# A gated two-layer block on eight cores: Toeplitz batches of one, two and five blocks, and another order of the feed-forward, norm and head work

## The chip, the cores and the metric

The kernel runs on the 8 cores of one Trainium2 chip. Each core computes one batch element and exchanges nothing with the others. The metric is the device time in microseconds of the slowest core; a lower number is better. Engine names in the rows: PE is TensorE's matmul, PEld its weight load, DVE is VectorE, ACT is ScalarE, POOL is GpSimd, SP is SyncE, which issues all DMAs here.

## The reference, cut to what matters

For each batch element, with x and the context of 128 x 256 floats:

```python
x = x + tanh(g_xattn[0]) * ssm_attention(ctx, ctx, layernorm(x), ssm_kernel, D, head_dim=8)
x = x + tanh(g_ffn[0])   * ternary_ffn(layernorm(x), w1, w3, w2)
x = x + tanh(g_xattn[1]) * attention(layernorm(x), ctx, Wq, Wk, Wv)     # 32 heads of 8, RMS norm on q and k
x = x + tanh(g_ffn[1])   * moe(layernorm(x))      # 16 experts, 4 per token, and a shared one

# ssm_attention: per head, kv[i, j, t] = k[i, t] v[j, t]
#   y = causal convolution of kv with ssm_kernel over t
#   out[j, t] = sum over i of (y + kv * D[head])[i, j, t] * q[i, t]
# ternary_ffn: (silu(x @ q(w1)) * (x @ q(w3))) @ q(w2)
#   q(w) = clip(round(w / s), -1, 1) * s   with   s = mean(abs(w))
```

## The kernel before

The program is one straight line per engine, written out by hand: every engine has its own list of instructions, and semaphores alone tie them. So the order in the code is the order on each queue, and an instruction that waits holds everything behind it on its engine. SP issues all loads at the start; they land in the order of issue.

**Stage 1, the Toeplitz stage.** The convolution and the product with q are turned into matmuls over 8 blocks of 32 time steps. `mix` (L839) multiplies the normalized x by the context keys of a block and leaves the products in PSUM; block b has 256 - 32 b columns in each of 4 groups. DVE multiplies them by the Toeplitz values `toe` and writes `tapped` (L571). `gather` (L845) multiplies `tapped` by the context values and sums all blocks in one bank. PSUM doesn't hold all products of `mix`, so the blocks go in three parts, set by `PART`: blocks 0 and 1, then 2 to 4, then 5 to 7. A part may only overwrite banks that DVE has read. The term with D goes its own way: POOL forms `qk` (L374), PE multiplies it by a block-diagonal matrix of D (L872), ACT scales it (L416), POOL multiplies it by the context (L380) and adds x (L382). DVE then makes x1 (L630) and the centered xc (L566). `keep_warm` (L831) is a matmul of ones whose result nobody reads.

**Stage 2, the feed-forward layer.** Each of w1, w3 and w2 is loaded in two halves. ACT sums the magnitudes (L420), PE adds them over the partitions (`weight_sums`, L854), DVE makes thresholds (L602, L603) and two masks per half: `above` (L608) is 1 where the weight is over half the mean, `below` (L612) is -1 where it is under minus half the mean. PE multiplies by each mask by itself, for a high and a low part of x (`xh`, `xl`), at L898: 32 matmuls. The result goes through Silu (ACT, L435), the product g (DVE, L672), six transposes (L923), and again a high and a low part (`gh_f` ACT L444, `gl_f` DVE L678). w2 is quantized another way: ACT scales and rounds (L440), DVE clamps (L623), ACT takes the offset away (L450). Then 12 matmuls (L932), and DVE forms x2 (L693).

**Stage 3, the second attention.** The key projection (L891) runs behind the transposes of g. ACT squares it (L453) and copies it (L454). DVE sums the squares by head (L686) and works out the reciprocal root with a guess and a polynomial (L655 to L665); part of this chain stands ahead of x2 on DVE's queue. Query projection (L943), the same norm for q (L709 to L665), queries (L736), scores (L977), exp (ACT L488), values (L990) follow. The result is turned back in three groups of heads (`turned`, L997), whose places in PSUM are `OV_AT`, and divided (L746, L748).

**Stage 4, the experts.** Eight pairs of experts and the shared expert (c = 8) in a software pipeline on PE: `up` (L1033), `transposes` (L1047), `down` (L1057), with copies of ACT (L503, L519), Silu (L509) and products of DVE (L781, L791) in between.

## Time and profile before

| | |
|---|---|
| median of 3 runs | 84.51 us (84.5 to 85.63) |
| profiled execution, its own time | 84.31 us |
| its span on the slowest core (core 7) | 82.5 us (cores: 81.7 to 82.5) |
| granted TensorE clock, all cores | 1.000 |
| PE busy | 72.7 us (88%) |
| DVE busy | 41.6 us (50%) |
| ACT busy | 40.3 us (49%) |
| POOL busy | 8.1 us (10%) |

The span runs from the first to the last instruction of a core, in microseconds from the start of that core; 1.8 us of the execution's time lie outside it. Line numbers in the rows are those of the kernel before. A busy share is a mean over stages with different limits; what ends each stage is read from the chain of waits.

### The profile page before, as it was taken

How to read it: one execution, taken by the hardware profiler on the slowest of the kernel's cores; microseconds unless marked ns; L12 is line 12 of the kernel's file. 1: busy time of each engine (PE TensorE's matmuls, PEld its weight loads, DVE VectorE, ACT ScalarE, POOL GpSimd, SP SyncE). 2: the span in 40 equal slices, each digit the busy share in tenths (PEclk: the TensorE clock that was granted, in tenths of full speed). 3: DMA queues.
4: the chain of work that ended last, by engine and by line, in shares of the span. 5: the costliest groups of instructions: out<-in, count | busy, mean ns of one | idle time of the engine just before them, and what ended most of it. 6: DMA issues, size and time to landing. Idle time of an engine off the chain costs nothing.

```text
span 82.5 us, 1453 instructions; the slowest of 8 cores (81.7 to 82.5 us)
## 1 busy us (share of the span) xinstructions
PE 72.7 (88%) x529; PEld 56.5 (68%) x529; DVE 41.6 (50%) x133; ACT 40.3 (49%) x90; POOL 8.1 (10%) x25
## 2 busy tenths in 40 slices
PE   4997969999887696789997999999999999998960
PEld 4986648999667584665566566667777776796830
DVE  0515966999393897995356368432405041340020
ACT  6437159474689616549790325553342424164100
POOL 6074035040000003000000200000000000000000
DMA  1879989999999999999998100000000000000001
GB/s 27 161 183 310 274 242 279 365 319 338 320 329 363 325 327 338 339 342 308 338 316 336 75 0 0 0 0 0 0 0 8 0 0 0 0 0 0 0 0 64
DMA packets 3462, 13.67 MB, mean 166 GB/s; under 512 B 384, under 2 KB 1024, under 8 KB 2688
## 3 DMA queue, kind: packets, MB, share of 16 engines
q1 hardware_dynamic: 3456, 13.58, 51.8%
q8 instruction: 4, 0.07, 0.3%
q14 instruction: 2, 0.02, 0.0%
HBM read 13.45 MB, written 0.13 MB: 165 GB/s over the span
## 4 chain that ended last, share of the span: by engine, by line
PE 73%; DVE 14%; ACT 5%; issue 3%; DVEq 0%; ACTq 0%
PE ps L1033 25%; PE ps L1057 13%; PE ps L831 10%; PE ps L898 5%; PE ps L990 4%; PE ps L839 3%; PE ps L845 3%; PE ps L1047 3%; PE ps L977 2%; ACT tern L450 2%; DVE queries L736 2%; DVE tapped L571 1%; PE ps L854 1%; PE ps L943 1%; ACT gh_f L444 1%
## 5 line engine op out<-in xcount | busy, mean ns | idle before, releaser
L1033 PE MATMUL ps<-wpair,xr 128*128 128x352 f32 (+1 forms) x64 | 20.1, 462 | 0.2 <-DVE xr L764 0.2
L1033 PEld LDWEIGHTS ps<-wpair,xr 128*128 128x128 f32 x64 | 11.7, 190 | 5.9 <-DVE xr L764 0.3
L831 PE MATMUL ps<-ones 128*128 128x128 f32 x76 | 12.4, 315 | 1.7 <-DVE ones L574 1.1
L831 PEld LDWEIGHTS ps<-ones 128*128 128x128 f32 x76 | 11.1, 225 | 2.1 <-DVE ones L574 1.1
L1057 PE MATMUL ps<-wpair,gt 128*128 128x256 f32 x44 | 10.9, 381 | 0.2 <-ACT gt L519 0.2
L519 ACT COPY gt<-ps 128x384 f32<-128x384 f32 (+1 forms) x8 | 3.5, 453 | 13.3 <-PE ps L1047 13.3
L1057 PEld LDWEIGHTS ps<-wpair,gt 128*128 128x128 f32 x44 | 8.2, 190 | 2.3 <-ACT gt L519 0.5
L791 DVE TENSOR_TENSOR gg<-sg,prob 128x352 f32<-128x352 f32 x8 | 4.2, 525 | 10.6 <-ACT sg L509 10.4
L571 DVE TENSOR_TENSOR tapped<-ps,toe 128x512 f32<-128x512 f32 (+6 forms) x11 | 5.7, 584 | 3.1 <-PE ps L839 3.1
L781 DVE TENSOR_TENSOR pr<-ps,s 128x352 f32<-128x352 f32 x8 | 4.2, 525 | 5.3 <-PE ps L1033 5.2
L509 ACT ACTIVATE sg<-pr,rs3sq 128x352 f32<-128x352 f32 x8 | 4.7, 590 | 2.6 <-DVE pr L781 2.6
L488 ACT ACTIVATE pexp<-ps 128x512 f32<-128x512 f32 x8 | 4.5, 598 | 1.6 <-PE ps L977 1.4
L503 ACT COPY s<-ps 128x352 f32<-128x352 f32 x8 | 3.6, 450 | 2.5 <-PE ps L1033 2.5
L420 ACT ACTIVATE tern<-wf 128x682 fp32r<-128x682 f32 (+1 forms) x6 | 4.7, 784 | 0.0
L839 PE MATMUL ps<-xc,keys 32*128 32x256 f32 (+7 forms) x64 | 3.4, 352 | 0.7 <-ACT skip L416 0.7
L839 PEld LDWEIGHTS ps<-xc,keys 32*128 32x128 f32 x64 | 2.9, 217 | 1.5 <-DVE tapped L571 1.1
L369 POOL TENSOR_TENSOR rstd<-var,nhalf 128x1 f32<-128x1 f32 x3 | 2.1, 690 | 17.3 <-DVE var L766 13.8
L1047 PE MATMUL ps<-pk,gg 128*128 128x128 f32 x22 | 3.5, 273 | 0.0
L990 PE MATMUL ps<-pexp,vz 128*32 128x128 f32 x64 | 3.4, 284 | 0.0
L1047 PEld LDWEIGHTS ps<-pk,gg 128*128 128x128 f32 x22 | 2.8, 141 | 0.9 <-issue 0.2
L817 DVE SCALAR_TENSOR_TENSOR x<-ps,tgate,x 128x256 f32<-128x256 f32 x1 | 0.5, 483 | 5.5 <-PE ps L1057 5.5
L977 PE MATMUL ps<-queries,kT 64*128 64x256 f32 x16 | 2.8, 368 | 0.4 <-DVE queries L736 0.4
(163 smaller groups left out, 108.2 us busy)
## 6 DMA issues: line engine op xcount, KB each, us to landing
wpair<-in_pairs SPq DMA_DIRECT2D x6, 1088.0 KB, 24.1
wf<-in_w SPq DMA_DIRECT2D x4, 341.0 KB, 7.4
wpair<-in_pairs SPq DMA_DIRECT2D x1, 976.0 KB, 14.0
wpair<-in_pairs SPq DMA_DIRECT2D x1, 960.0 KB, 23.8
wf<-in_w SPq DMA_DIRECT2D x2, 384.0 KB, 9.5
ctxp<-in_wkv SPq DMA_DIRECT2D x1, 640.0 KB, 11.6
wshared<-in_shared SPq DMA_DIRECT2D x1, 608.0 KB, 31.9
toe<-in_ssm SPq DMA_DIRECT2D x2, 256.0 KB, 4.5
```

The lines of the kernel that those rows point to most:

```text
L420: nc.scalar.activation(tern[w][:, half_of(w, h)], wraw_f[w][:, half_of(w, h)], ACT.Abs, accum_out=asum[:, w, h:h + 1]).then_inc(abs_done, 1)
L488: nc.scalar.activation(pexp[p % PBUF], score_banks(p), ACT.Exp, scale=float(AD) ** -0.5).then_inc(exp_done, 1)
L509: nc.scalar.activation(sg[c % 2], pr[c % 2], ACT.Silu, scale=rs3sq).then_inc(sg_done, 1)
L571: nc.vector.tensor_tensor(tapped[:, g0:g1, OFF[b]:OFF[b] + SPAN[b]], ps[:, bank + g0:bank + g1, at:at + SPAN[b]], toe[:, g0:g1, 0:SPAN[b]] ...
L781: nc.vector.tensor_tensor(pr[c % 2], hbank(c, 1)[:, 0:C2], s1[c % 2], ALU.mult).then_inc(pr_done, 1)
L831: nc.tensor.matmul(ps[:, bank, 0:cols].rearrange("p (r n) -> p r n", n=P), ones, ones.unsqueeze(1).broadcast_to([P, cols // P, P]), start= ...
L839: last = nc.tensor.matmul(ps[:, PART_BANK[part] + i, at:at + SPAN[b]], keys[rows, b].rearrange("p a s -> p (a s)"), xc[0][rows, SB * b:D], ...
L977: last = nc.tensor.matmul(score_banks(p)[:, r], kT[tile, p, :], queries[tile, p], start=True, stop=True, tile_position=(2 * 32 * r, 0), sk ...
L990: last = nc.tensor.matmul(pv_at[p // VS][32 * c:32 * (c + 1)], vz[:, 4 * p + c, :], pexp[p % PBUF][:, c // 2, c % 2, :], start=p % VS == 0 ...
L1033: last = nc.tensor.matmul(hbank(c, w)[:, 0:b.shape[-1]], a, b, start=n == 0, stop=n == len(terms[w]) - 1)
L1047: last = nc.tensor.transpose(gbank(c)[:, j * P:(j + 1) * P], src[:, at:at + P], ident)
L1057: last = nc.tensor.matmul(moe_acc, a, b, start=c == 0 and n == 0, stop=c == STEPS - 1 and n == len(terms) - 1, skip_group_check=True)
```

## The change

**Toeplitz stage.** `PART` becomes blocks 0, then 1 and 2, then 3 to 7. The whole path of D over `qk` and `skip` is gone (one matmul, one ACT instruction, three POOL instructions). Instead POOL builds a small tile `diag` (128 x 128) from two new pieces that come along with the context load, and adds it to the 32 first columns of each group of `toe`, in place, in two instructions of 64 columns. DVE waits for these additions instead of for the loads of `toe`, and multiplies in another order. The pack load shrinks from 278 to 146 columns and is issued behind both halves of w1; the context load grows from 260 to 300 columns.

**Feed-forward layer.** The sums of w3 are taken ahead of the first up matmul, those of w2 between w1's and w3's. The second half of w3 gets one combined mask (`both`: `below`, then one scalar_tensor_tensor that adds `above` to it), so w3 takes 12 matmuls in place of 16. The first half of w2 gets the two masks `above` and `below` from DVE, ahead of and behind g; only its second half still goes through round, clamp and offset. The down matmuls become 18 in place of 12, sorted by what they need. `fscale` is made early.

**Norms.** The key projection is laid around the transposes of g, ACT squares it between the two high parts, and of the key norm only the sum, the scale and the guess still stand ahead of x2 on DVE. The variance of x2 comes from a Square with accumulation on ACT instead of bn_stats on DVE.

**Heads and experts.** `OV_AT` moves to banks 7 and 6, which scores have left by then; `turned(0)` moves behind piece 5 and `turned(1)` behind piece 6, and DVE takes a group ahead of dividing the one before. In the experts, the transposes of pair 6 go ahead of the shared expert's `up`, and ACT's copy of pair 6 ahead of its copy for the shared expert.

The diff, cut to its core:

```diff
-PART = [0, 2, 5, NSB]
+PART = [0, 1, 3, NSB]
...
-        OV_AT = ((5, 2), (4, 2), (4, 3))
+        OV_AT = ((7, 0), (6, 0), (4, 2))
...
-            pool.wait_ge(xc_ready, 1)
             pool.wait_ge(s_ctx, 16)
-            nc.gpsimd.tensor_tensor(qk, xc[0], cnat, ALU.mult).then_inc(qk_ready, 1)
+            nc.gpsimd.tensor_tensor(diag, same_place.unsqueeze(1).broadcast_to([P, GROUPS, SB]),
+                                    d_head.unsqueeze(2).broadcast_to([P, GROUPS, SB]), ALU.mult).then_inc(diag_built, 1)
+            pool.wait_ge(diag_built, 1)
+            for i in range(2):
+                pool.wait_ge(s_toe[i], 16)
+                near = toe[:, 2 * i:2 * i + 2, 0:SB]
+                nc.gpsimd.tensor_tensor(near, near, diag[:, 2 * i:2 * i + 2], ALU.add).then_inc(diag_added, 1)
...
+                if i == 0:
+                    act.wait_ge(kproj_done, 2)
+                    nc.scalar.activation(ksq, ps[:, KV_BANK, 0:D], ACT.Square).then_inc(k_squared, 1)
+
+            act.wait_ge(clamped, 1)
+            nc.scalar.activation(tern[2][:, c], wraw_f[2][:, c], ACT.Identity, bias=round_down).then_inc(tern2_ready, 1)
             nc.scalar.copy(kraw, ps[:, KV_BANK, 0:D]).then_inc(k_taken, 1)
             nc.scalar.activation(warm, tgate[:, 0:1], ACT.Exp)
             act.wait_ge(xcT_done, 2)
             nc.scalar.copy(xr2[:, 0, :], ps[:, LN2_BANKS[0], 0:P]).then_inc(xr2_act, 1)
+            act.wait_ge(xc_ready, 3)
+            nc.scalar.activation(xsq, xc[2], ACT.Square, accum_out=ssq).then_inc(ssq_done, 1)
...
+                if c == SHARED:
+                    third(c - 2)
                 if c < STEPS:
                     first(c)
-                if c >= 2:
+                if c >= 2 and c != SHARED:
                     third(c - 2)
...
-            dve.wait_ge(s_toe[0], 16)
+            dve.wait_ge(diag_added, 1)
             dve.wait_ge(mixed_done, 1)
             toeplitz(0, 0, 2)
-            toeplitz(1, 0, 2)
-            dve.wait_ge(s_toe[1], 16)
-            toeplitz(0, 2, 4)
-            toeplitz(1, 2, 4)
             dve.wait_ge(mixed_done, 2)
-            toeplitz(2, 0, 4)
-            toeplitz(3, 0, 4)
-            toeplitz(4, 0, 1)
-            toeplitz(4, 1, 4)
+            for b in range(PART[1], PART[2]):
+                toeplitz(b, 0, 2)
+            dve.wait_ge(diag_added, 2)
+            for b in range(PART[2]):
+                toeplitz(b, 2, 4)
...
+            def both(w, h):
+                c = half_of(w, h)
+                below(w, h)
+                dve.wait_ge(below_done, 2 * w + h + 1)
+                nc.vector.scalar_tensor_tensor(tern[w][:, c], wraw_f[w][:, c], half_mean[:, w:w + 1], lower[w][:, c].bitcast(F32),
+                                               ALU.is_gt, ALU.add).then_inc(above_done, 1)
...
+            above(1, 0)
+            below(1, 0)
+            both(1, 1)
...
+            dve.wait_ge(asum_done, 3)
+            nc.vector.reciprocal(inv2, ps[:, SUM_BANK, 2:3])
+            thresholds(2)
+            dve.wait_ge(fs_ready, 1)
+            nc.vector.tensor_scalar(fscale, fs_a, half_mean[:, 2:3], 4.0, ALU.mult, ALU.mult).then_inc(fs_ready, 1)
+            above(2, 0)
...
-            clamp2(0)
-            clamp2(1)
+            below(2, 0)
+            clamp2()
...
+            dve.wait_ge(k_squared, 1)
             link(nc.vector.tensor_reduce(nss[0], ksq.rearrange("p (h d) -> p h d", d=AD), AX.X, ALU.add))
+            link(nc.vector.tensor_scalar(nrv[0], nss[0], 1.0 / AD, RMS_EPS, ALU.mult, ALU.add))
             link(guess(0))
-            square_guess(0)
+            dve.wait_ge(fs_ready, 2)
             dve.wait_ge(down_done, 1)
-            dve.wait_ge(fs_ready, 2)
             link(nc.vector.scalar_tensor_tensor(x2, ffn_acc, fscale, x1, ALU.mult, ALU.add, accum_out=xsum[1]))
             center(2, x2)
+            square_guess(0)
...
-            attended(0).then_inc(att_ready, 1)
             taken(1)
-            attended(1).then_inc(att_ready, 1)
+            attended(0)
             taken(2)
-            dve.wait_ge(att_ready, 2)
+            attended(1)
             link(attended(2))
...
+            pe.wait_ge(toeplitz_done, 1)
+            keep_warm(PART_BANK[2], 5)
             pe.wait_ge(toeplitz_done, 4)
+            mix(2)
             pe.wait_ge(vals_ready, 1)
             gather(0)
-            gather(1)
-            pe.wait_ge(qk_ready, 1)
-            pe.wait_ge(s_pack, 16)
-            nc.tensor.matmul(ps[:, SKIP_BANK, D:2 * D], d_block, qk, start=True, stop=True, skip_group_check=True).then_inc(skip_done, 1)
-            pe.wait_ge(toeplitz_done, 7)
-            pe.wait_ge(skip_taken, 1)
-            mix(2)
-            pe.wait_ge(toeplitz_done, 8)
+            pe.wait_ge(toeplitz_done, 6)
             for b in range(PART[1], PART[2]):
                 gather(b)
             for b in range(PART[2], NSB):
...
+            weight_sums(1)
...
+            weight_sums(2)
+            pe.wait_ge(above_done, 3)
+            up_part(1, 0, xh1, t3, first=True)
+            up_part(1, 0, xl1, t3)
+            pe.wait_ge(below_done, 3)
+            up_part(1, 0, xh1, n3)
+            up_part(1, 0, xl1, n3)
+            pe.wait_ge(above_done, 4)
+            up_part(1, 1, xh1, t3)
+            up_part(1, 1, xl1, t3, final=True)
...
+            pe.wait_ge(s_wkv, 16)
             for i in range(2):
+                nc.tensor.matmul(ps[:, KV_BANK, 0:D], ctoken[:, i, :], wkv[:, i, 0:D], start=i == 0,
+                                 stop=i == KD - 1).then_inc(kproj_done, 1)
                 pe.wait_ge(g_ready, i + 1)
...
+            pe.wait_ge(gh_done, 1)
+            pe.wait_ge(above_done, 5)
+            down_part(0, gh_f, t2, first=True)
+            pe.wait_ge(below_done, 5)
+            down_part(0, gh_f, n2)
+            pe.wait_ge(gl_done, 1)
+            down_part(0, gl_f, t2)
+            down_part(0, gl_f, n2)
+            pe.wait_ge(gh_done, 2)
+            pe.wait_ge(tern2_ready, 1)
+            down_part(1, gh_f, t2)
+            pe.wait_ge(gl_done, 2)
+            down_part(1, gl_f, t2, final=True).then_inc(down_done, 1)
+            keep_warm(3, 4)
...
-                if p == VS + 1:
-                    turned(0)
-                elif p == 2 * VS:
-                    turned(1)
+                if p >= 2 * VS - 1 and p + 1 < PIECES_A:
+                    turned(p - 2 * VS + 1)
...
             for i in range(STEPS):
+                if i == SHARED:
+                    transposes(SHARED - 2)
                 up(i)
                 if i >= 3:
                     down(i - 3)
-                if i >= 2:
+                if 2 <= i < SHARED:
                     transposes(i - 2)
```

On PE, in the Toeplitz stage, before (xc_65 is the normalized x; L839 is `mix`, L845 `gather`, L831 `keep_warm`, L872 the matmul for D):

```order
L831 MATMUL ps<-ones 128x128 x9
L839 MATMUL ps<-xc_65,keys 128x256 x4
L839 MATMUL ps<-xc_65,keys 128x224 x4
L839 MATMUL ps<-xc_65,keys 128x192 x4
L839 MATMUL ps<-xc_65,keys 128x160 x4
L839 MATMUL ps<-xc_65,keys 128x128 x4
L831 MATMUL ps<-ones 128x128 x4
L845 MATMUL ps<-tapped,vals 32x256 x4
L845 MATMUL ps<-tapped,vals 32x224 x4
L872 MATMUL ps<-qk,pk 128x256
L839 MATMUL ps<-xc_65,keys 128x96 x4
L839 MATMUL ps<-xc_65,keys 128x64 x4
```

And now (L825 is `mix`, L831 `gather`, L817 `keep_warm`):

```order
L817 MATMUL ps<-ones 128x128 x9
L825 MATMUL ps<-xc_65,keys 128x256 x4
L825 MATMUL ps<-xc_65,keys 128x224 x4
L825 MATMUL ps<-xc_65,keys 128x192 x4
L817 MATMUL ps<-ones 128x128 x5
L825 MATMUL ps<-xc_65,keys 128x160 x4
L825 MATMUL ps<-xc_65,keys 128x128 x4
L825 MATMUL ps<-xc_65,keys 128x96 x4
L825 MATMUL ps<-xc_65,keys 128x64 x4
L825 MATMUL ps<-xc_65,keys 128x32 x4
L831 MATMUL ps<-tapped,vals 32x256 x4
```

Every `mix` now stands ahead of every `gather`; before, two blocks were gathered and D's matmul done ahead of the last three.

On DVE, around x2, before (g, gl_f, then the key norm nss, nrv, nry, nrt, then x_62, which is x2):

```order
L672 TENSOR_TENSOR g<-ps,sil 128x298
L623 TENSOR_SCALAR wf_159<-wf_159 128x768 x2
L678 TENSOR_TENSOR gl_f<-ps,gh_f 128x384 x2
L683 TENSOR_SCALAR fscale<-fs_a,half_mean 128x1
L686 TENSOR_REDUCE nss_109<-ksq 128x32
L687 TENSOR_SCALAR nrv_111<-nss_109 128x32
L655 TENSOR_SCALAR nry_113<-nrv_111 128x32
L659 TENSOR_TENSOR nrt_115<-nry_113 128x32
L660 TENSOR_SCALAR nry_113<-nry_113 128x32
L661 TENSOR_TENSOR nrv_111<-nrt_115,nrv_111 128x32
L693 SCALAR_TENSOR_TENSOR x_62,xsum_100<-ps,fscale,x_61 128x256
```

And now, from the last instruction ahead of g on:

```order
L596 TENSOR_SCALAR tern_161<-wf_158,half_mean 128x768
L666 TENSOR_TENSOR g<-ps,sil 128x384
L666 TENSOR_TENSOR g<-ps,sil 128x298
L600 TENSOR_SCALAR lower_151<-wf_158,neg_half 128x768
L613 TENSOR_SCALAR wf_158<-wf_158 128x768
L672 TENSOR_TENSOR gl_f<-ps,gh_f 128x384 x2
L676 TENSOR_REDUCE nss_107<-ksq 128x32
L677 TENSOR_SCALAR nrv_109<-nss_107 128x32
L649 TENSOR_SCALAR nry_111<-nrv_109 128x32
L681 SCALAR_TENSOR_TENSOR x_62,xsum_98<-ps,fscale,x_61 128x256
```

Three steps of the key norm have left the place ahead of x2, and a mask of w2 stands ahead of g.

On PE, at the end of the experts, before (L1033 `up`, L1057 `down`, L1047 `transposes`):

```order
L1033 MATMUL ps<-wshared,xr_90 128x176 x4
L1057 MATMUL ps<-wpair_139,gt_172 128x256 x3
L1047 MATMUL ps<-pk,gg 128x128 x6
L1057 MATMUL ps<-wpair_140,gt_171 128x256 x3
L1047 MATMUL ps<-pk,gg_s 128x128 x2
```

And now:

```order
L1047 MATMUL ps<-pk,gg 128x128 x6
L1033 MATMUL ps<-wshared,xr_90 128x176 x4
L1057 MATMUL ps<-wpair_137,gt_171 128x256 x3
L1047 MATMUL ps<-pk,gg 128x128 x3
L1057 MATMUL ps<-wpair_138,gt_170 128x256 x3
L1047 MATMUL ps<-pk,gg_s 128x128 x2
```

Three of the six transposes, those of pair 6, have moved ahead of the shared expert's four up matmuls.

## Rows read from the trace of the kernel before

**Rows 1.** The page, part 4: shares of the span in the chain that ended last

```profile
PE 73%; DVE 14%; ACT 5%; issue 3%; DVEq 0%; ACTq 0%
```

**Rows 2.** Chain of waits, Toeplitz stage: start us, length us, what

```profile
5.27 1.66 PE ps L839 x16
...
10.45 0.64 PE ps L872 x2
...
11.18 0.48 ACT skip L416
...
11.79 0.87 PE ps L839 x24
```

**Rows 3.** Timeline of the same stage: start, length, engine, line, out<-in, [idle before <-releaser]

```profile
4.57 0.41 DVE L583 TENSOR_SCALAR xc<-x,mv,rstd 128x256 f32<-128x256 f32 x1 [0.45 <-POOL rstd L369]
5.06 0.72 POOL L374 TENSOR_TENSOR qk<-xc,ctxm 128x256 f32<-128x256 f32 x1 [0.53 <-DVE xc L583]
7.03 4.61 DVE L571 TENSOR_TENSOR tapped<-ps,toe 128x512 f32<-128x512 f32 x8 [2.04 <-PE ps L839]
12.72 1.09 DVE L571 TENSOR_TENSOR tapped<-ps,toe 128x384 f32<-128x384 f32 x3 [1.09 <-PE ps L839]
14.20 0.48 DVE L630 SCALAR_TENSOR_TENSOR x<-ps,tgate,x0p 128x256 f32<-128x256 f32 x1 [0.31 <-PE ps L845]
```

**Rows 4.** The tile toe: its two loads' issue (first and last start), and issue to landing

```profile
L327 SPq DMA_DIRECT2D toe<-in_ssm x2: 422/426/429, 1.6 to 2.6; - x2
...
DMA to landing us min/median/max: 4.3/4.5/4.7
```

**Rows 5.** Groups of instructions by shape: count | busy us, mean ns of one | idle

```profile
L571 DVE TENSOR_TENSOR tapped<-ps,toe 128x512 f32<-128x512 f32 x2 | 1.4, 686 | 2.0 <-PE ps L839 2.0
...
L571 DVE TENSOR_TENSOR tapped<-ps,toe 128x768 f32<-128x768 f32 x1 | 0.9, 946 | 0.0
...
L608 DVE TENSOR_SCALAR tern<-wf,half_mean 128x682 fp32r<-128x682 f32 x4 | 2.3, 572 | 0.1
```

**Rows 6.** Chain of waits, up matmuls and weight sums of the feed-forward layer

```profile
16.33 1.31 PE ps L898 x8
...
17.98 2.64 PE ps L898 x16
20.62 0.34 PE ps L854 x4
```

**Rows 7.** Timeline: the scale factor behind the masks, then g

```profile
20.23 0.27 DVE L647 TENSOR_SCALAR fs_a<-rstd,half_mean,tgate 128x1 f32<-128x1 f32 x1
...
22.29 0.93 DVE L672 TENSOR_TENSOR g<-ps,sil 128x384 f32<-128x384 f32 x2 [1.06 <-issue]
```

**Rows 8.** Chain of waits, from the transposes of g to x2

```profile
23.00 0.53 PE ps L923 x3
...
23.55 0.86 ACT gh_f L444 x2
24.41 1.66 ACT tern L450 x2
26.07 0.27 ACT ksq L453
...
26.63 0.43 DVE nss L686
...
28.06 0.50 DVE x L693 x2
```

**Rows 9.** Timeline: the seventh of 12 down matmuls, the last one, and keep_warm

```profile
26.12 0.39 PE L932 MATMUL ps<-tern,gh_f 128*128 128x256 f32 x1
...
26.80 0.28 PE L932 MATMUL ps<-tern,gl_f 128*128 128x256 f32 x1
...
26.92 1.28 PE L831 MATMUL ps<-ones 128*128 128x128 f32 x10
```

**Rows 10.** Chain of waits, the first turned head group, and the end of the experts

```profile
40.57 0.26 PE ps L997
...
75.23 0.49 ACT gt L519
```

**Rows 11.** Timeline: keep_warm at the start; POOL's reciprocal root beside a DVE mask, and alone

```profile
1.05 4.21 PE L831 MATMUL ps<-ones 128*128 128x128 f32 x18 [1.05 <-DVE ones L574]
...
16.62 0.57 DVE L608 TENSOR_SCALAR tern<-wf,half_mean 128x682 fp32r<-128x682 f32 x1
16.78 0.92 POOL L369 TENSOR_TENSOR rstd<-var,nhalf 128x1 f32<-128x1 f32 x1 [1.47 <-DVE var L638]
...
46.23 0.55 POOL L369 TENSOR_TENSOR rstd<-var,nhalf 128x1 f32<-128x1 f32 x1 [13.80 <-DVE var L766]
```

**Rows 12.** Stretches: us, PE PEld DVE ACT POOL busy (count), granted clock, DMA share, GB/s

```profile
22.30:25.30 3.00, 1.75 (x12) 1.29 (x11) 2.91 (x7) 2.66 (x5) 0.00 (x0) 1.00 0.96 328
...
45.75:72.37 26.62, 26.62 (x108) 18.83 (x109) 9.81 (x28) 9.76 (x23) 0.55 (x1) 1.00 0.01 3
```

164 lines of the change are left out of this document (59 added, 105 removed).

## The prediction, made before the changed kernel had run

> **What bounds the kernel now.** I read the chain of waits first. PE holds 73% of it and DVE 14% [rows 1], so a gain must come from PE's waits, from less work on PE, or from DVE and ACT work where PE waits for it. Then I read the chain and the timeline stage by stage, for the places where another engine has the chain.
>
> In the Toeplitz stage DVE has two holes: 2.04 us ahead of its first product, and 1.09 us ahead of its last three [rows 3]. The second ends only when PE has done the last `mix`, and that waits for ACT's copy of D's result, which waits for D's matmul [rows 2]. In the feed-forward layer PE has the chain up to the end of the up matmuls [rows 6]; then it goes through the high parts and both offset instructions on ACT, ACT's square and copy of the keys, and the key norm on DVE, which stands ahead of x2: the down matmuls are over at about 26.95 [rows 9], and x2 starts at 28.06 [rows 8]. In the experts PE is busy in 26.62 of 26.62 us [rows 12], with one wait near the end, for ACT's copy [rows 10].
>
> **Toeplitz stage, about -0.8 us.** The path of D leaves POOL, PE and ACT; DVE multiplies as many elements as before in as many instructions, so its 4.61 + 1.09 = 5.70 us [rows 3] stay. What moves is when it can run. `mix` of blocks 0 and 1 took 1.66 us from 5.27 [rows 2]; block 0 alone should be done at about 6.1, blocks 1 and 2 at about 7.3. The first half of `toe` is there at 1.6 + 4.3 = 5.9, the second at 2.6 + 4.7 = 7.3 [rows 4]. POOL's additions are new. The nearest row is its product of 256 columns in 0.72 [rows 3]; the trace shows no smaller product, so I bound each of the three by 0.18 (a quarter, for 64 of 256 columns) and 0.72, and take 0.3 for an addition, since its columns are a quarter. The build of `diag` follows the reciprocal root at about 4.6 and ends before 5.4 even at 0.72, ahead of the load. So the first product starts at 6.25 in place of 7.03. A product of 512 elements takes 0.69, one of 768 0.95 [rows 5], about 1 ns per element over a fixed part. The second product waits for `mix` until 7.3; the fourth, which is what the big `mix` waits for, ends at about 9.0, the sixth at 10.05. The five blocks of that `mix` are 40 matmul entries; 24 took 0.87 [rows 2], so 1.5, until 10.55. DVE idles 0.5 there, then does the last five in 2.5, until 13.05. From its last product to x1 before: the last three products end at 13.81, x1 starts at 14.20 [rows 3]; bias_half has left that place, so 0.35. x1 starts at 13.4 in place of 14.20. Bounds: -0.2, if nothing starts ahead of 7.3 and POOL's second addition takes 0.72; -1.3, if DVE doesn't idle at all.
>
> **From x1 to g, about -0.3.** PE: the sums of w3 now stand ahead of the up matmuls (0.34, as the row of one pair of sums [rows 6]) and no longer between them, which is nothing in the sum. The up matmuls are 28 in place of 32; 24 took 1.31 + 2.64 [rows 6], 0.165 each, so 0.66 less. From x1 at 13.4 PE starts them at 16.33 - 0.8 + 0.34 = 15.87 and ends at 15.87 + 28 x 0.165 + 0.34 = 20.8. DVE is later: `both` is `below` as before and a scalar_tensor_tensor of 682 elements in place of the 0.57 of an `above` [rows 5]. No row has one of that size. Two-input products take 0.69 for 512 and 0.95 for 768, so 0.86 for 682 by these; the lower bound is the 0.57 of the mask. It also waits for its own input, so about 0.45 more in all. bias_half adds 0.1. The scale factor then starts at 20.23 - 0.8 + 0.1 + 0.45 = 20.0, and behind it stand the reciprocal, two thresholds, fscale and the first mask of w2 (one of 768 elements, 0.6): 1.2 in all. g starts at 21.2 in place of 22.29 [rows 7]. So DVE takes the place of PE as what g waits for, and 0.4 of what PE gains is lost. Bounds of this part: 0 and -0.7 (PE alone).
>
> **From g to x2, about -1.6.** Before, 28.06 - 22.29 = 5.77. Now: transposes start 0.71 behind g, as before (23.00 - 22.29), and take 0.53; ACT's first high part 0.43, the square of the keys 0.38, the second high part 0.43, one offset of 0.94 in place of two; then six down matmuls. Their pace is (26.80 - 26.12) / 6 = 0.11 [rows 9], so 0.7. Sum 4.1 to 4.2, so x2 at about 25.4. Beside this path: the first half of w2 has 12 down matmuls in place of 6, 1.4, and these run from the first high part at 22.9 to 24.3, ahead of the offset's end at 24.6. DVE's mask and clamp behind g (1.1) end at 23.1, ahead of the offset's start. On DVE the low part, sum, scale and guess of the keys take 0.55 + 0.43 + 0.22 + 0.22 behind the second high part at 23.65 and end at 25.1, 0.3 ahead of x2. This cover is thin: each us that the keys' square is late beyond it delays x2 by as much. Bounds: -1.0 (the three steps that left DVE's queue alone are 0.6, the second offset and the round of one half most of the rest) and -2.1 (the square of the keys hides as well).
>
> **To the end of the second attention, about -0.1.** The three norm steps and ACT's square for the variance lie behind xc and beside the transposes and the query projection; one keep_warm less stands ahead of the query projection. The variance step would be late only if ACT's square ended behind the second polynomial step; then the key path moves, which has until the queries. In the heads, `turned(0)` (0.26 [rows 10]) moves within the same run of PE, which is worth no work; the waits beside it are about 0.1. Bounds: +0.2 and -0.4.
>
> **Experts, -0.5.** PE waits from 75.23 for ACT's copy of 0.49 [rows 10] because six transposes stand together. With three of them ahead of `up`, the copy of pair 6 runs beside `up` and `down`, and that of pair 7 beside a `down`. All 0.55 with its hand-over goes; nothing is next, as the last copy has a `down` over it too. Bounds: -0.3 and -0.55.
>
> **Sum.** -0.8 - 0.3 - 1.6 - 0.1 - 0.5 = -3.3. The profiled execution took 84.31, so 81.0 like for like; the median of the runs is 0.20 over it, so I forecast **81.2 us**. All weak bounds together give -1.3, all strong ones -5.05; since they won't all fall on one side, this case's own range is 80.3 to 82.3. A change of under 2%, 1.7 us, can't be told from none in such a measurement.
>
> **POOL and DVE on one port.** POOL's reciprocal root took 0.92 beside a DVE mask that ran until 17.19, and 0.55 with DVE idle [rows 11]: it was held for about as long as the mask ran. Now POOL's build of `diag` starts within some 0.05 us of DVE's normalization of x [rows 3], and before it waited for it. If POOL takes the port first and DVE needs it, the normalization, on which all of `mix` hangs, starts up to 0.4 late. Against it: the normalization took 0.41 for 256 elements, as long in proportion as a product and far from the 0.57 for 682 of a mask [rows 3, 5], so I take it as an instruction that leaves POOL alone, and price it at nothing. The rival gives 81.2 + 0.4 = 81.6. The Trainium skill, page "SBUF — State Buffer", section "Who interferes with whom", says that the pair of ports that both engines use is locked for a whole instruction by whichever starts first, and that a DVE instruction outside its two-port modes and with at most one SBUF input never contends; by this rule the trace's 0.92 is such a lock.
>
> **Rivals.**
> 1. The early start of the Toeplitz stage doesn't come: POOL's additions or the order of the products hold DVE, and the five-block `mix` leaves a hole as long as the old one. For it: the big `mix` must now follow the fourth product and lasts 1.5 in place of 0.87. Against it: D's chain of 0.64 and 0.48 is gone [rows 2]. The gain falls to 3.3 - 0.8 = 2.5: 82.0.
> 2. x2 stays behind the key norm: PE gives the second key matmul late, the square is late, and DVE's three steps end behind the down matmuls. It costs at most the 1.0 that they take, and leaves 82.2.
> 3. Slower: TensorE's clock drops to its lower level in the new hole of about 1.1 us ahead of the transposes of g. At the start of the program one keep_warm matmul took 4.21 / 18 = 0.23 us, later 1.28 / 10 = 0.13 [rows 9, 11]. It decides once PE does over 5 us of full-rate work at the lower rate, as that costs about 5 x 0.8 = 4 and then some: the stretch from g to the queries has about that much, and the time would be 86 or more. Against it: PE is busy in 1.75 of the 3.00 us from 22.30 on, and the granted clock there is 1.00 [rows 12]; the new holes are no longer than these.
> 4. The port, above: 81.6.
>
> **Chances.** Forecast 0.66, rival 1 0.12, rival 2 0.09, rival 4 0.06, rival 3 0.04, and 0.03 for a mishap between no change and the forecast. The range for 8 in 10 is 80.0 to 82.7: it takes in rivals 1, 2 and 4 with some error on both sides. Faster by over 2% means under 82.82: all of the forecast and of rival 4, most of rivals 1 and 2, in sum 0.86. Within 2%: 0.09. Slower by over 2%: 0.05.
>
> **What would show each step.** In the changed kernel's timeline: the first Toeplitz product starts at about 6.25 and x1 at 13.4; a hole of about 0.5 us on DVE ahead of the last five products; normalization of x in 0.41 right behind the reciprocal root; g starts behind DVE's mask of w2, not behind PE, at 21.2; the down matmuls end just ahead of x2 at 25.4, and the guess of the key norm 0.3 before; the first up matmul of the experts 2.8 earlier than 45.75; no wait for ACT's copy in the last 7 us. The forecast is wrong if x1 isn't earlier, if x2 starts over 0.2 behind the last down matmul, or if the granted clock leaves 1.00 on both dies.

## The result and the profile after

The changed kernel took 81.86 us (median of 4 runs, 81.75 to 82.57) against 85.06 us for the kernel before beside it (4 runs, 84.50 to 85.63). The ratio is 0.964, with a 95% interval of 0.9535 to 0.9746: faster. The profiled execution took 81.75 us, 2.56 less than the 84.31 of before; I had forecast 3.3 less. In undo_toeplitz, undo_tail, no_warm and key_behind below, cores 0 to 3 were granted a clock of 0.97 to 0.99, and in one run of undo_heads (91.62 us) cores 4 to 7 one of 0.83 to 0.87, which makes these totals longer, so I compare stages there and for the first four, where nothing else is said, read them on cores 4 to 7. The page of after, its head, part 1 and the first line of part 4 (this line answers to [rows 1]):

```profile
span 80.0 us, 1446 instructions; the slowest of 8 cores (79.4 to 80.0 us)
PE 72.2 (90%) x527; PEld 56.0 (70%) x527; DVE 42.2 (53%) x133; ACT 39.2 (49%) x89; POOL 6.9 (9%) x25
...
PE 79%; DVE 15%; issue 2%; ACT 1%; DVEq 0%
```

ACT is down to 1% of the chain from 5%: its copy of D's result, its key copies and the second offset no longer stand on it. Stage by stage, as medians over the 8 cores of the two profiles (the marks are the starts of x1, g, x2, of the experts' first up matmul and of the last sum, x4):

| | before | after | moved | forecast |
|---|---|---|---|---|
| start to x1 | 13.95 | 13.51 | -0.44 | -0.8 |
| x1 to g | 8.08 | 7.58 | -0.50 | -0.3 |
| g to x2 | 5.77 | 4.92 | -0.85 | -1.6 |
| x2 to the experts | 17.70 | 17.52 | -0.18 | -0.1 |
| experts to x4 | 33.99 | 33.48 | -0.51 | -0.5 |

Of the -0.44 at x1, 0.16 is there already when the normalization of x starts (4.65 against 4.81). Two terms are about half as large as forecast, and both belong to work that should have been ready in time. Three stretches of core 0 show it. First the Toeplitz stage, in the timeline (start us, length us, engine, line, tiles, in brackets the idle time before and who ended it), which answers to [rows 3]:

```profile
4.70 0.40 POOL L375 TENSOR_TENSOR diag<-ctxm 128x128 f32<-128x128 f32 x1
4.77 0.48 DVE L574 TENSOR_SCALAR xc<-x,mv,rstd 128x256 f32<-128x256 f32 x1 [0.55 <-POOL rstd L371]
5.30 2.36 PE L825 MATMUL ps<-xc,keys 32*128 32x256 f32 x24
5.76 0.32 POOL L381 TENSOR_TENSOR toe<-toe,diag 128x64 f32<-128x64 f32 x1 [0.66 <-DMA toe<-in_ssm]
6.68 0.69 DVE L562 TENSOR_TENSOR tapped<-ps,toe 128x512 f32<-128x512 f32 x1 [1.44 <-PE ps L825]
7.74 2.68 DVE L562 TENSOR_TENSOR tapped<-ps,toe 128x448 f32<-128x448 f32 x5 [0.36 <-PE ps L825]
9.48 1.37 PE L825 MATMUL ps<-xc,keys 32*128 32x160 f32 x40 [0.51 <-DVE tapped L562]
10.91 2.41 DVE L562 TENSOR_TENSOR tapped<-ps,toe 128x640 f32<-128x640 f32 x5 [0.49 <-PE ps L825]
13.72 0.48 DVE L617 SCALAR_TENSOR_TENSOR x<-ps,tgate,x 128x256 f32<-128x256 f32 x1 [0.39 <-PE ps L831]
```

The middle is as forecast: three batches with a hole of 0.49 us ahead of the last five products, a `mix` of 40 matmuls in 1.37, POOL's additions at 0.32 each. The beginning isn't: the first product starts at 6.68 instead of 6.25 (median of the cores 6.60; before it was 6.63).

Then the end of w3's masks and g, which answers to [rows 7]:

```profile
19.29 0.93 DVE L607 SCALAR_TENSOR_TENSOR tern<-wf,half_mean,lower 128x682 fp32r<-128x682 f32 x1
...
20.70 0.48 PE L881 MATMUL ps<-tern,xl 128*128 128x384 f32 x2
20.77 0.61 DVE L596 TENSOR_SCALAR tern<-wf,half_mean 128x768 fp32r<-128x768 f32 x1
...
21.29 0.93 DVE L666 TENSOR_TENSOR g<-ps,sil 128x384 f32<-128x384 f32 x2
```

g starts directly behind DVE's mask of w2, some 0.1 us after PE's last up matmul. Last the end of the down matmuls and x2, which answers to [rows 8, 9]:

```profile
24.70 0.59 PE L921 MATMUL ps<-tern,gh_f 128*128 128x256 f32 x3
24.89 0.18 DVE L649 TENSOR_SCALAR nry<-nrv 128x32 int32<-128x32 int32 x1
25.13 0.51 PE L921 MATMUL ps<-tern,gl_f 128*128 128x256 f32 x3
...
26.21 0.48 DVE L681 SCALAR_TENSOR_TENSOR x<-ps,fscale,x 128x256 f32<-128x256 f32 x1 [1.14 <-PE ps L921]
```

The last down matmul ends at 25.64 and the guess of the key norm (L649) at 25.07; both inputs of x2 are there, and DVE still starts it only at 26.21. On each of the 8 cores this gap is 0.55 to 0.57 us. The chain of waits names no engine in it, only "issue", behind an instruction of DVE's queue (DVEq) of the line of the wait:

```profile
23.20 2.45 PE ps L921 x18
25.66 0.03 issue
25.68 0.05 DVEq L680
25.73 0.48 issue
26.21 0.50 DVE x L681 x2
```

### The profile page after: what moved, and what is told of

Read it like the earlier page. It is cut to its first block, busy times and chain, and to the rows that moved or that the text cites. A ratio compares the mean times of both kernels' runs of the same rounds, so it can differ in the third digit from the quotient of the medians.

```text
span 80.0 us, 1446 instructions; the slowest of 8 cores (79.4 to 80.0 us)
## 1 busy us (share of the span) xinstructions
PE 72.2 (90%) x527; PEld 56.0 (70%) x527; DVE 42.2 (53%) x133; ACT 39.2 (49%) x89; POOL 6.9 (9%) x25
## 4 chain that ended last, share of the span: by engine, by line
PE 79%; DVE 15%; issue 2%; ACT 1%; DVEq 0%
PE ps L1033 26%; PE ps L1057 13%; PE ps L817 7%; PE ps L881 6%; PE ps L825 5%; PE ps L992 4%; PE ps L831 3%; PE ps L1047 3%; PE ps L921 3%; PE ps L981 2%; DVE tapped L562 2%; DVE queries L723 2%; PE ps L840 2%; PE ps L947 1%; PE ps L917 1%
## 5 line engine op out<-in xcount | busy, mean ns | idle before, releaser
L1033 PE MATMUL ps<-wpair,xr 128*128 128x352 f32 (+1 forms) x64 | 20.1, 462 | 0.2 <-DVE xr L750 0.2
L1033 PEld LDWEIGHTS ps<-wpair,xr 128*128 128x128 f32 x64 | 11.7, 190 | 5.9 <-DVE xr L750 0.3
L817 PE MATMUL ps<-ones 128*128 128x128 f32 x74 | 12.2, 317 | 1.1 <-DVE ones L565 1.1
L817 PEld LDWEIGHTS ps<-ones 128*128 128x128 f32 x74 | 10.9, 225 | 1.5 <-DVE ones L565 1.1
L1057 PE MATMUL ps<-wpair,gt 128*128 128x256 f32 x44 | 10.8, 379 | 0.0
L1057 PEld LDWEIGHTS ps<-wpair,gt 128*128 128x128 f32 x44 | 8.2, 190 | 1.8
L562 DVE TENSOR_TENSOR tapped<-ps,toe 128x512 f32<-128x512 f32 (+5 forms) x11 | 5.8, 586 | 2.3 <-PE ps L825 2.3
L767 DVE TENSOR_TENSOR pr<-ps,s 128x352 f32<-128x352 f32 x8 | 4.2, 525 | 5.3 <-PE ps L1033 5.2
L825 PE MATMUL ps<-xc,keys 32*128 32x256 f32 (+7 forms) x64 | 3.7, 380 | 0.5 <-DVE tapped L562 0.5
L825 PEld LDWEIGHTS ps<-xc,keys 32*128 32x128 f32 x64 | 3.1, 234 | 1.2 <-DVE tapped L562 0.7
L1047 PE MATMUL ps<-pk,gg 128*128 128x128 f32 x22 | 3.5, 273 | 0.0
L1047 PEld LDWEIGHTS ps<-pk,gg 128*128 128x128 f32 x22 | 2.8, 140 | 0.9 <-issue 0.2
```

Of the source, the lines that this page charges most:

```text
L562: nc.vector.tensor_tensor(tapped[:, g0:g1, OFF[b]:OFF[b] + SPAN[b]], ps[:, bank + g0:bank + g1, at:at + SPAN[b]], toe[:, g0:g1, 0:SPAN[b]] ...
L817: nc.tensor.matmul(ps[:, bank, 0:cols].rearrange("p (r n) -> p r n", n=P), ones, ones.unsqueeze(1).broadcast_to([P, cols // P, P]), start= ...
L825: last = nc.tensor.matmul(ps[:, PART_BANK[part] + i, at:at + SPAN[b]], keys[rows, b].rearrange("p a s -> p (a s)"), xc[0][rows, SB * b:D], ...
L1033: last = nc.tensor.matmul(hbank(c, w)[:, 0:b.shape[-1]], a, b, start=n == 0, stop=n == len(terms[w]) - 1)
L1047: last = nc.tensor.transpose(gbank(c)[:, j * P:(j + 1) * P], src[:, at:at + P], ident)
L1057: last = nc.tensor.matmul(moe_acc, a, b, start=c == 0 and n == 0, stop=c == STEPS - 1 and n == len(terms) - 1, skip_group_check=True)
```

## The experiments

All line numbers are those of the changed kernel, and so is the code wherever an edit isn't shown. Each stage is measured between two marks in each core's timeline, as the medians of the stages behind x1 repeat to about 0.02 us where the total varies by a microsecond. Two stages vary from core to core: the Toeplitz stage, and x1 to g on some cores (both below).

### The conv stage as before: undo_toeplitz

The old parts, the old path of D and the old order of the products; the edit is the first half of the diff above, backwards.

> The changed kernel with its Toeplitz stage as before (parts of two, three, three blocks, D over its own matmul and POOL, loads in the old order); all else changed. Theory A (the stage gave what the cores' medians say, 13.95 to 13.51 at x1): span about 0.4 to 0.5 us over the changed kernel's, x1 at about 13.9, hole of 1.1 us ahead of the last three products back. Rival (the gain of the stage is lost again in the feed-forward layer, because the magnitude sums of w3 then wait for their load): span within 0.15 us of the changed kernel's.

Measured: 83.69 us (83.24 to 84.55, 5 runs). From the start of xc (L574, the normalization of x) to x1 it takes 9.00 us as median of all 8 cores, 9.05 in the kernel before, and the hole of 1.09 us ahead of the last three products is back. The ten profiles of kernels with the new Toeplitz stage have 80 cores; their median is 8.60, but the medians of the single profiles lie between 8.42 and 9.15, so one profile can't tell this gain. Over all, the stage's gain is 0.4 us, half of what I had put down. The spans of cores 4 to 7, averaged over all runs, are 80.36 us here and 80.20 in undo_tail (next), which is the changed kernel plus 0.5: by these the stage is worth 0.6 to 0.7. g to x2 (4.90) is the changed kernel's.

The rival of this run comes true on some cores. The sums of w3 now stand ahead of the first up matmul, so PE waits there for the load of w3's second half. On core 3 of the changed kernel x1 starts at 12.87, and ACT gets this load only at 14.34:

```profile
14.34 0.77 ACT L419 ACTIVATE tern<-wf 128x682 fp32r<-128x682 f32 x1 [1.15 <-DMA wf<-in_w]
```

There x1 to g takes 8.19 us. In the nine profiles with the new Toeplitz stage and the joined mask (no_diag apart), x1 to g is 7.57 to 7.62 us on 56 of 72 cores, and 7.66 to 8.43 on the 16 where this half lands 0.9 us or more behind x1. In undo_toeplitz and parts_old, whose x1 is later, it is 7.58 on all 16 cores. So an earlier x1 is worth less where the load is late: on average x1 comes 0.50 earlier than in undo_toeplitz, and g 0.40.

### The experts' end as before: undo_tail

```diff
@@ PE
-                if i == SHARED:
-                    transposes(SHARED - 2)
                 up(i)
...
-                if 2 <= i < SHARED:
+                if i >= 2:
                     transposes(i - 2)
```

> The changed kernel with the old order at the end of the experts (transposes of pair 6 and 7 together, ACT's copy of pair 6 behind the shared expert's). Theory A: ACT's copy of 0.49 is waited for again and the stretch from the first up matmul of the experts to x4 goes from 33.5 back to 34.0, all else the same: 0.5 us slower. Rival (the copy is hidden in another way): under 0.15.

Not shown is the same edit on ACT, whose copy of pair 6 stands behind its copy for the shared expert again.

Measured: 83.28 us (82.93 to 84.30, 6 runs). Experts to x4: 33.99 us, against 33.48 with the new order. Timeline of core 5 of this kernel, PE's wait for ACT's copy as in [rows 10]:

```profile
73.01 0.86 ACT L517 COPY gt<-ps 128x384 f32<-128x384 f32 x2 [1.55 <-PE ps L1045]
...
73.54 1.56 PE L1055 MATMUL ps<-wpair,gt 128*128 128x256 f32 x6 [0.24 <-ACT gt L517]
```

In the changed kernel (core 0) the copy runs beside the shared expert's up matmuls, and PE doesn't wait:

```profile
71.25 0.47 ACT L517 COPY gt<-ps 128x384 f32<-128x384 f32 x1
...
71.71 1.46 PE L1057 MATMUL ps<-wpair,gt 128*128 128x256 f32 x6
```

This term, 0.5, is shown.

### Is it the matmuls queued behind? no_warm

```diff
-            keep_warm(3, 4)
             pe.wait_ge(xc_ready, 3)
```

The `keep_warm` behind the down matmuls is gone; if the signal of the last down matmul were held up by the eight entries behind it, x2 would come earlier.

> The changed kernel without the four keep_warm matmuls behind the last down matmul. In the changed kernel x2 starts 0.55 us behind the modelled end of the last down matmul on every core. Theory 1 (matmuls queued behind the last one hold the hand-over): x2 starts under 0.15 behind it, and all that follows is 0.4 earlier. Theory 2 (something on DVE, such as the key norm's guess right ahead) and theory 3 (the fp32r down matmuls really end later than their rows say): the 0.55 stays. In no theory does a colder PE matter: the hole is under 1.5 us.

Measured: 83.12 us (one run). x2 starts 0.55 us behind the last down matmul on all 8 cores, as before the edit. This cause falls.

But the sentence that a colder PE doesn't matter was wrong. Without these matmuls PE stands still for 1.48 us behind the last down matmul, where the changed kernel has 0.6, and on four of the eight cores (0, 2, 4 and 7) the granted clock is 0.50, the lower of TensorE's two levels (1.2 and 2.4 GHz), for 3.4 us from about 28.3 on. Two stretches of core 4, in the changed kernel and here (us; busy times and counts of PE, PEld, DVE, ACT, POOL; granted clock, DMA share, GB/s):

```profile
28.40:31.70 3.30, 2.49 (x17) 2.01 (x16) 2.90 (x13) 1.74 (x7) 0.73 (x1) 1.00 1.01 349
28.40:31.70 3.30, 3.30 (x8) 2.13 (x8) 2.10 (x9) 1.06 (x4) 0.72 (x1) 0.50 1.01 347
```

From x2 to the experts these four cores take 17.69 to 18.32 us, the other four 17.51 to 17.53 as in the changed kernel. In no other profile do the rows show the clock fall at this place. So in this one run the missing `keep_warm` cost up to 0.8 us on a core; why it did on four and not on the other four, which stood still as long, isn't shown.

### Is it the key norm standing ahead? key_behind

```diff
-            dve.wait_ge(k_squared, 1)
-            link(nc.vector.tensor_reduce(nss[0], ...))
-            link(nc.vector.tensor_scalar(nrv[0], nss[0], ...))
-            link(guess(0))
             dve.wait_ge(fs_ready, 2)
             dve.wait_ge(down_done, 1)
             link(nc.vector.scalar_tensor_tensor(x2, ...))
             center(2, x2)
+            (the same four lines)
```

> The changed kernel with the sum, scale and guess of the key norm moved behind x2 and xc on DVE, so that nothing of DVE's stands between the low parts and x2. Theory 2 (DVE's guess right ahead of the wait costs the 0.48 us): x2 starts under 0.15 behind the last down matmul. Theories 1 and 3: the 0.55 stays, and the key path is later by up to 0.8, which the queries would not see, or see only in part.

Measured: 82.83 us (82.54 to 84.05, 3 runs). x2 starts 0.11 us behind the last down matmul on all 8 cores. So the gap goes with the key norm. But from x2 to the queries it now takes 8.03 us and no longer 7.57, as the moved steps and the rest of the chain stand in a row there; from the down matmuls to the queries it is 8.13 us in both kernels, and nothing is gained.

This was not yet the cause. With the key norm behind it, x2 also has one wait less: the last instruction that it has to follow on DVE (`dve_chain`) is gone. The instructions of DVE around x2 with the semaphores that each waits for, in the changed kernel:

```
46 L676 TENSOR_REDUCE nss_107<-ksq 128x32 [waits k_squared]
49 L681 SCALAR_TENSOR_TENSOR x_62,xsum_98<-ps,fscale,x_61 128x256 [waits down_done,fs_ready,dve_chain]
```

### One wait moved: wait_apart and wait_five

```diff
+            dve.wait_ge(fs_ready, 2)
             dve.wait_ge(k_squared, 1)
             link(nc.vector.tensor_reduce(nss[0], ...))
             link(nc.vector.tensor_scalar(nrv[0], nss[0], ...))
             link(guess(0))
-            dve.wait_ge(fs_ready, 2)
             dve.wait_ge(down_done, 1)
             link(nc.vector.scalar_tensor_tensor(x2, ...))
```

`fs_ready` stood at 2 over 4 us earlier (fscale is written in front of g), so no instruction starts later for it. The changed kernel itself ran beside it, as after_again and after_five.

> The changed kernel itself, as the companion of the runs beside it. Both theories: 81.9 us, x2 starting 0.55 us behind the end of the last down matmul, the first product at 6.6.

> One wait moved: fs_ready is waited for ahead of the sum of the key norm, and no longer at x2, so that x2 waits for two semaphores (down_done and the DVE's own chain) and no longer for three. Everything else as in the changed kernel, the key norm's three instructions ahead of x2 too. Theory A (the third semaphore costs: down_done is waited for in an instruction of its own, and x2 is taken up 0.45 us after it): x2 starts 0.10 us behind the last down matmul, and since nothing is moved behind it, all that follows is earlier by 0.45: 81.4 us. Theory B (what costs is the key norm standing directly ahead, as the guess that writes int32): x2 stays 0.55 behind the last matmul and the time at 81.9.

Measured: after_again 82.57 us (82.17 to 82.85, 4 runs; 0.9731 of the kernel before, 0.9689 to 0.9772), wait_apart 82.02 us (81.48 to 82.54, 4 runs; 0.9669, 0.9600 to 0.9738). x2 starts 0.55 us behind the last down matmul on all cores of the one, 0.11 on all cores of the other; from there to the queries 8.12 and 7.68. Both were run again in five rounds.

> The changed kernel again, in five rounds beside the next one. Both theories: 82.0 to 82.6 us; x2 0.55 us behind the last down matmul on every core.

> The kernel with the wait for fs_ready moved ahead of the key norm's sum again, in five rounds. Theory A (x2's three waits cost 0.45 us, and nothing takes it back): 0.45 us less than the changed kernel beside it, and from the end of the down matmuls to the queries 7.68 us where the changed kernel has 8.13. Rival (the earlier run beside it differed by its start alone, which varies by as much): no difference.

Measured: after_five 81.77 us (81.63 to 82.75, 6 runs; 0.9687, 0.9625 to 0.9749), wait_five 81.94 us (81.42 to 82.57, 6 runs; 0.9672, 0.9619 to 0.9725). Timeline and chain of core 0 of wait_five, beside the last two fences on the changed kernel:

```profile
24.70 0.18 DVE L649 TENSOR_SCALAR nry<-nrv 128x32 int32<-128x32 int32 x1
24.94 0.52 PE L921 MATMUL ps<-tern,gl_f 128*128 128x256 f32 x3
...
25.58 0.48 DVE L681 SCALAR_TENSOR_TENSOR x<-ps,fscale,x 128x256 f32<-128x256 f32 x1 [0.70 <-PE ps L921]
```

```profile
25.50 0.02 DVEq L680
25.52 0.05 issue
25.58 0.50 DVE x L681 x2
```

The key norm stands where it stood, and the "issue" of 0.48 is 0.05. In the two profiles theory A holds on 16 cores of 16, and theory B falls: with three semaphores at this place DVE takes x2 up 0.43 us later than with two. Nothing takes it back up to the last sum (g to x2 4.47 instead of 4.90, all later stages within 0.01). In the total it can't be told from none in medians of 6 runs each, since a run's time is that of the slowest of 8 cores and these vary by up to a microsecond with the start. The spans of all cores averaged, which lose that, went from 79.97 to 79.51 us in the first pair of kernels (32 spans each) and from 79.63 to 79.32 in the second (48 each), with an error of about 0.1 on each difference. The median of all ten runs is 82.33 with three waits and 81.94 with two.

Three semaphores don't always cost this. In the kernel before, x1 waited for three as well (L630), and on core 4 it started at 13.85, when the last gather (12.73, 1.05 long) had ended at 13.78. In the changed kernel the experts' product `pr` (L767) waits for three from pair 2 on, and on all 48 occasions (6 on each of 8 cores) it started 0.08 us behind the last of them. In both, the semaphore that comes last is the first that the code waits for; at x2 `fs_ready`, met long ago, stands ahead of it. That this order is what decides wasn't tried. Shown is that the 0.43 goes when `fs_ready` is no longer waited for at this place. The Trainium skill, page "Perfetto Trace Analysis", section "Identifying Dependency Chains", says that an instruction which waits for several engines may get EventSemaphore instructions ahead of it with the waits that are left over. The trace agrees: the row DVEq L680 is one, with two waits (0.05 us) in the changed kernel and with one (0.02) in wait_five.

### What the first product waits for: no_diag and parts_old

```diff
-            nc.gpsimd.tensor_tensor(diag, ...).then_inc(diag_built, 1)
-            pool.wait_ge(diag_built, 1)
-            for i in range(2):
-                ...
-                nc.gpsimd.tensor_tensor(near, near, diag[:, 2 * i:2 * i + 2], ALU.add).then_inc(diag_added, 1)
...
-            dve.wait_ge(diag_added, 1)
+            dve.wait_ge(s_toe[0], 16)
```

> D's part is left out of the result: POOL neither builds the diagonal nor adds it, and DVE's products wait for the taps' transfers alone. Theory A (the first product waits for PE, whose four matmuls of the first block take 0.8 us instead of the 0.4 that I took for them): the first product stays at 6.6, xc at its shorter 0.42 us, x1 at 13.5. Theory B (it waits for POOL's addition, which ends within 0.1 us of PE on one core and behind it on another): the first product comes at 6.3 and x1 at 13.2.

Measured: 84.62 us (one run), and neither theory's numbers: the first product starts 2.53 us behind the start of xc (median), where the changed kernel has 1.94. The reason is in the timeline of core 0:

```profile
4.84 0.31 POOL L376 MEMSET kst<- 128x256 f32 x1
4.92 1.62 DVE L567 TENSOR_SCALAR xc<-x,mv,rstd 128x256 f32<-128x256 f32 x1 [0.26 <-POOL rstd L371]
5.08 0.31 POOL L376 MEMSET qst<- 128x256 f32 x1
5.34 0.95 POOL L378 MEMSET vz<- 128x1024 f32 x1
...
6.59 1.42 PE L818 MATMUL ps<-xc,keys 32*128 32x256 f32 x24 [1.33 <-DVE xc L567]
```

With the diagonal gone, POOL goes on to its memsets, and they run beside the normalization. On 5 of the 8 cores it takes 1.62 us instead of 0.48 and ends some 0.25 us behind the memset of 0.95; on the 3 others it takes 0.52 to 0.62 beside the same memsets, and that memset takes 1.09. What decides between the two stays open. So this kernel doesn't answer its question. It bears on another, rival 4's, below. Its long time has one more cause: on its slowest core, 2, the load of w3's second half came late, PE stood still for 1.76 us, and the granted clock was 0.50 for 3.4 us from 18.3 on; x1 to g took 10.91 us there. The other kernel keeps the diagonal and takes the batches back:

```diff
-PART = [0, 1, 3, NSB]
+PART = [0, 2, 5, NSB]
```

with the old order of the products, in which the products of block 0 and 1 in the third and fourth group wait for `diag_added` at 2.

> The diagonal as in the changed kernel, but the conv in batches of two, three and three blocks with the old order of the products. It splits the gain of the Toeplitz stage between the two edits. Theory A (the batches carry it): first product at 6.5, x1 at 13.95, so the diagonal alone is worth nothing here. Theory B (the diagonal carries it, since the skip matmul and three waits leave PE): x1 at 13.6, and the batches are worth 0.1.

Measured: 82.70 us (one run); first product at 7.20, 2.52 us behind xc's start, x1 at 14.05; from xc to x1 9.28 us. Theory B's numbers don't come: in this run the diagonal with the old batches gives nothing in sum. It does not do nothing, though. The hole ahead of the last three products is 0.53 us on every core, where it was 1.09 on every core of the kernel before; this gain is lost again at the first product, which starts 0.8 us later behind xc than before. That the batches carry the whole 0.4 isn't shown: the changed kernel itself took 9.15 us from xc to x1 in its profile beside this one, and 0.13 is less than such profiles differ by. Theory A has its x1 nearly (13.95) but not its first product at 6.5.

What the first product waits for can be read from the 80 cores with the new stage. It starts 1.90 us behind xc's start as median, 1.39 at the least; in the 16 with the old stage both are 1.70. Two things make it later than 1.39. The first is POOL's addition, which itself waits for the taps' landing: on 46 of the 80 cores the product starts 0.03 or 0.04 us behind its end. Core 1 of after_again:

```profile
5.04 0.48 DVE L574 TENSOR_SCALAR xc<-x,mv,rstd 128x256 f32<-128x256 f32 x1 [0.55 <-POOL rstd L371]
...
7.15 0.32 POOL L381 TENSOR_TENSOR toe<-toe,diag 128x64 f32<-128x64 f32 x1 [1.78 <-DMA toe<-in_ssm]
7.50 0.69 DVE L562 TENSOR_TENSOR tapped<-ps,toe 128x512 f32<-128x512 f32 x1 [1.98 <-POOL toe L381]
```

On the 34 others it starts 0.14 or 0.15 us behind the end of block 0's `mix`, as in core 0 above. The second thing is how long this `mix` takes: 0.71 to 0.74 us on 34 of the 80 cores, 1.02 to 1.24 on 28, and between on 18. The eight entries of it, and the last four of `keep_warm` ahead of it, on core 7 of key_behind and on core 0 of the changed kernel:

```profile
4.19 0.61 PE L817 MATMUL ps<-ones 128*128 128x128 f32 x4
4.93 0.71 PE L825 MATMUL ps<-xc,keys 32*128 32x256 f32 x8
```

```profile
4.20 1.06 PE L817 MATMUL ps<-ones 128*128 128x128 f32 x4
5.30 1.24 PE L825 MATMUL ps<-xc,keys 32*128 32x256 f32 x8
```

The rows give a granted clock of 1.00 for both stretches, but the matmuls of `keep_warm` don't agree: in the first they have gone over from one per 0.213 us to one per 0.11, half of it, before `mix` starts, and in the second they stay at 0.213 to the end. So PE starts `mix` at the upper of TensorE's two levels on one core and at the lower on the other. The records of the granted clock behind these rows bear it out: where one of its rise to 1.00 exists, it starts ahead of `mix` on 28 of 29 cores with a `mix` of 0.71 to 0.74 and behind the start of `mix` on all 20 of those that took 1.02 or more. From xc to x1 the cores with the short `mix` take 8.48 us, those with the long one 8.82.

### The second attention as before: undo_heads

The old order of the heads on PE and DVE, and the old banks (`OV_AT`); the semaphore `att_ready` is back as well. The norm of x2 and the number of `keep_warm` stay as in the changed kernel, so the text below expects more of this run than it takes back:

```diff
-        OV_AT = ((7, 0), (6, 0), (4, 2))
+        OV_AT = ((5, 2), (4, 2), (4, 3))
...
-                if p >= 2 * VS - 1 and p + 1 < PIECES_A:
-                    turned(p - 2 * VS + 1)
+                if p == VS + 1:
+                    turned(0)
+                elif p == 2 * VS:
+                    turned(1)
```

> The old second attention and old norm behind x2 (batch statistics on DVE, the attended heads turned between the score steps in the old banks, one keep_warm more), the rest as in the changed kernel. By my sum: from x2 to the experts' first matmul 0.1 us more than the 17.5 of the changed kernel. Rival by the two traces: 0.2 more. x1 and x2 as in the changed kernel; the key norm's three steps stand ahead of x2 still.

Measured: 82.20 us (82.07 to 91.62, 5 runs; 0.9705 of the kernel before, 0.9651 to 0.9759). x2 to the experts 17.75 us, against 17.52: 0.23, the rival's figure, and the head groups alone give it. x2 to the queries is 7.57 in both, as nothing was changed there. What the new norm is worth no run shows by itself; from x2 to the queries the kernel before took 7.52, so in the two profiles it is 0.05 slower.

### Both masks in one, taken back: both_apart

```diff
-            both(1, 1)
+            above(1, 1)
+            below(1, 1)
...
-            up_part(1, 1, xl1, t3, final=True)
+            up_part(1, 1, xl1, t3)
+            pe.wait_ge(below_done, 4)
+            up_part(1, 1, xh1, n3)
+            up_part(1, 1, xl1, n3, final=True)
```

> The last half of w3 gets its two masks by the two old instructions (0.58 and 0.52 us instead of 0.52 and 0.93) and four more up matmuls (0.95 us), all else as in the changed kernel. Theory A (PE sets g's time when the masks are apart, DVE by 0.1 when they are joined): the up matmuls end 0.9 later, g 0.8 later, at 21.9, and the time is 0.8 us up. Theory B (DVE's masks set it in both): g comes 0.3 earlier.

Measured: 83.08 us (one run). The up matmuls take 5.72 us and no longer 5.13, and from x1 to g it is 8.01 instead of 7.58. Theory A has the sign, and its size was too large: 0.6 and 0.43 instead of 0.9 and 0.8 (the 0.165 per up matmul of the prediction would have given 4 x 0.165 = 0.66). In the timeline of core 0 g now stands behind a hole in which DVE has no work left, not behind a mask:

```profile
19.69 0.61 DVE L596 TENSOR_SCALAR tern<-wf,half_mean 128x768 fp32r<-128x768 f32 x1
...
20.70 0.48 PE L882 MATMUL ps<-lower,xl 128*128 128x384 f32 x2
...
21.13 0.93 DVE L667 TENSOR_TENSOR g<-ps,sil 128x384 f32<-128x384 f32 x2 [0.83 <-issue]
```

So the joined mask is worth 0.43 of the 0.50 us of this stage.

## Why the prediction came out as it did

**The total** held: 81.86 us against 81.2, within the range of 80.0 to 82.7. It held by the width of the range more than by the terms: the profile gained 2.56 us of the 3.3 forecast, since two terms were too large, by 0.4 and by 0.75 us, and only partly made up by two that were too small (0.2 and 0.1). The 3.2 between the two medians flatters it, as the kernel before took 84.5 in two of its runs beside it and 85.6 in the other two.

**Toeplitz stage, forecast -0.8, measured -0.44** (from xc to x1, over all cores with either stage, -0.4). The step that failed is the first product at 6.25, by two of its terms. One is "block 0 alone should be done at about 6.1", half of the 1.66 us of both blocks. On the very core that I had read it from, block 0 ended at 6.43, and block 1 needed only some 0.45 more, as the matmuls got quicker on the way (kernel before, core 7):

```profile
5.20 1.24 PE L839 MATMUL ps<-xc,keys 32*128 32x256 f32 x8
```

With the 0.14 of hand-over this alone gives 6.57, and the median of the cores was 6.60. The other is the landing of the first half of `toe` at 5.9, with an addition of 0.3 behind it, which came from one core. On the 8 cores of the profile after, POOL starts its first addition between 5.76 and 6.58, and in other runs as late as 7.15. Before, the `mix` of two blocks mostly hid such a landing, and its removal uncovered it: the addition stands behind the landing, where the product used to be able to follow it directly. The rest of the term came as worked out: POOL 0.40, 0.32 and 0.32 within my bounds of 0.18 and 0.72, the hole of 0.5, five last products in 2.41. At its best the stage took 8.00 us from xc to x1, 1.0 less than before; so the whole gain is there on a core whose taps are early and whose PE is at the upper level when `mix` starts. Half of rival 1 (82.0) came with this: POOL's additions do hold DVE on 46 of the 80 cores, but the five-block `mix` leaves a hole of 0.49 and not one as long as the old.

**x1 to g, forecast -0.3, measured -0.50.** The step held that DVE takes PE's place in front of g: `both` 0.93 against my 0.86, g behind the mask of w2. DVE's extra time was put 0.2 too high. The sentence that the sums of w3 ahead of the up matmuls are "nothing in the sum" left out their load: on 2 of the 8 cores PE waited for it, and the stage took 7.88 and 8.19.

**g to x2, forecast -1.6, measured -0.85.** This term was mis-sized by 0.75 in two steps. The path to the end of the down matmuls I had at 4.1 to 4.2 us from g; it is 4.36, and 0.10 more to x2. On core 0 the last six down matmuls wait 0.14 for their signal and take 0.94. I had 0.7, from (26.80 - 26.12) / 6; but from the seventh to the twelfth start there are five steps of 0.136, and the last one's own 0.28 comes on top, which gives 0.96. The larger part is the 0.43 us with which DVE takes up an instruction that waits for three semaphores. I had listed what would prove me wrong, "x2 starts over 0.2 behind the last down matmul", and it did, by 0.55 to 0.57: by my own sign the account of this step was wrong, though the total fell into the range. In the kernel before the same three waits stood there, but x2 followed the key norm on DVE's queue [rows 8], so there was no hole to see. And -0.85 lies outside my bounds of -1.0 and -2.1. The mechanism, that the key norm and the second offset leave the path, is right: rival 2 would have had the guess end behind the down matmuls, and it ended 0.57 us ahead of their end.

**Second attention, forecast -0.1, measured -0.18.** undo_heads puts 0.23 on the head groups, where my text called the move of `turned` worth no work and the waits beside it about 0.1. The norm, taken from the two profiles alone, gave nothing (0.05 slower).

**Experts, forecast -0.5, measured -0.51,** and 0.51 again when taken back.

**The port.** I had priced the overlap of POOL's `diag` with the normalization at nothing, with 0.4 in a rival. It cost 0.07: 0.48 against 0.41 on every core. But my reason, that this instruction leaves POOL alone, is wrong: beside POOL's memsets it took 1.62 us (5 of the 8 cores of no_diag). That it is cheap here because POOL has one short instruction there and then waits for the taps is my reading, and not shown by a run of its own. The Trainium skill, page "SBUF — State Buffer", section "Who interferes with whom", counts tensor_scalar among the instructions that can take the shared pair of ports and gives it to whichever comes first, for the whole instruction. By this rule the 1.62 is such a lock, and the trace agrees in that POOL's memset had started 0.08 us ahead; but DVE was held over a row of memsets and not over one. Beside `diag`, which had started 0.07 us ahead and ran 0.40, such a lock would have cost 0.33, and 0.07 was measured. The query norm shows another delay of this kind. In core 0 of the changed kernel and in core 4 of key_behind:

```profile
29.91 0.73 POOL L395 TENSOR_TENSOR kst<-kraw,kst 128x256 fp32r<-128x256 f32 x1 [12.61 <-ACT kst L460]
29.98 0.69 DVE L697 TENSOR_SCALAR nrv<-nss,qeps 128x32 f32<-128x32 f32 x1
```

```profile
30.01 0.24 DVE L697 TENSOR_SCALAR nrv<-nss,qeps 128x32 f32<-128x32 f32 x1
30.16 0.72 POOL L395 TENSOR_TENSOR kst<-kraw,kst 128x256 fp32r<-128x256 f32 x1 [12.84 <-ACT kst L460]
30.28 0.64 DVE L649 TENSOR_SCALAR nry<-nrv 128x32 int32<-128x32 int32 x1
```

Whichever small DVE instruction starts just behind POOL's takes 0.64 or 0.69 us instead of about 0.2, until POOL is done. No kernel without this overlap was run.

**The clock** stayed at 1.00 on 7 of 8 cores and at 0.996 on one by the rows, so rival 3 didn't come. Its mechanism is real, as no_warm shows: with PE idle for 1.48 us instead of 0.6 the granted clock fell to 0.50 on four cores. It cost those cores 0.2 to 0.8 us, not the 4 and more that I had priced.

## What to carry to other kernels

Where a transfer feeds an early step, take its landing from all cores, since the slowest core makes the time: making the step ahead of it shorter is worth only what the latest landing leaves. Don't divide the time of a row that stands for several matmuls: look at where each of its parts ends, above all near the start, where the pace of the matmuls doubles on the way. An order that moves work off an engine's queue can uncover how that engine waits; look at the semaphores of the instruction that will then wait, and try the waits that were met long ago on an earlier instruction. And before POOL work is removed or moved, look at which DVE instruction its next piece will run beside.

## What the runs showed that I had not expected

- DVE took x2 up 0.54 to 0.57 us behind PE's last matmul with three semaphores to wait for (80 cores of ten profiles), and 0.11 or 0.12 with two (24 cores of three).
- The normalization of x, 128 x 256 elements, took 0.41 us alone, 0.48 beside a POOL product of 0.40, and 1.62 beside POOL's memsets on five cores of eight.
- The `mix` of block 0 took 0.71 or 1.24 us, by the level of TensorE's clock at which it started; the rows show a granted clock of 1.00 both times, and the pace of the matmuls ahead of it tells them apart.
- Eight matmul entries whose result nobody reads kept PE's clock up: without them, in one run, it fell to 0.50 on four of eight cores, behind 1.48 us in which PE stood still.
